# Row maxima added in PSUM by matmuls, second pass one stage behind the scores, and a new order at the end of attention

**Profiler page.** The page is one execution under the profiler, slowest core; times in us unless marked ns, Lnnn a source line. Parts: engine busy times, 40 slices in busy tenths (PEclk is TensorE's granted clock), DMA queues, the critical chain, the costliest instruction groups (busy, mean ns, idle before and its releaser), DMA issues.

```text
span 180.6 us, 3192 instructions; the slowest of 8 cores (177.9 to 180.6 us)
## 1 busy us (share of the span) xinstructions
PE 161.3 (89%) x1204; PEld 118.2 (65%) x1204; DVE 137.7 (76%) x292; ACT 110.5 (61%) x152; POOL 55.8 (31%) x35
## 2 busy tenths in 40 slices
PE   7896998998499989989899877999999999999960
PEld 7755885644235445445445356899999999888840
DVE  4066596687638889889737798969999999999262
ACT  1102046697987999999986696458659644454000
POOL 8200235991186855647665002000000000000011
PEclk9999999999958999999999999999999999999997
DMA  5999999999999888999992030000000000000003
GB/s 122 209 259 319 335 332 326 277 220 331 289 335 252 255 240 301 266 308 303 324 337 110 0 101 17 4 0 0 0 4 0 0 4 4 0 0 0 0 0 116
DMA packets 9999, 28.45 MB, mean 157 GB/s; under 512 B 1280, under 2 KB 3328, under 8 KB 9856
## 3 DMA queue, kind: packets, MB, share of 16 engines
q1 hardware_dynamic: 9264, 27.79, 50.9%
q10 hardware_dynamic: 720, 0.46, 1.2%
HBM read 26.94 MB, written 0.52 MB: 152 GB/s over the span
## 4 chain that ended last, share of the span: by engine, by line
PE 65%; ACT 13%; DMA 7%; DVE 6%; issue 5%; SPq 1%; POOL 1%; POOLq 0%; ACTq 0%; DVEq 0%
PE PS L941 11%; PE PS L942 11%; PE PS L943 11%; DMA wqT<-wq 7%; PE PS L737 6%; ACT sg L316 5%; ACT Pt L372 5%; PE PS L715 4%; PE PS L762 4%; PE PS L847 4%; PE PS L822 3%; PE PS L811 3%; PE PS L796 3%; PE PS L723 2%; PE PS L812 1%
## 5 line engine op out<-in xcount | busy, mean ns | idle before, releaser
L283 POOL TENSOR_TENSOR ring<-ring,base 128x1024 f32<-128x1024 f32 x19 | 44.6, 2355 | 30.0 <-DMA ring<-ws 23.6
L546 DVE CUSTOM_DVE_ANT_0 masked<-PS,mk 128x256 bf16<-128x256 f32 (+1 forms) x64 | 33.1, 547 | 11.4 <-PE PS L762 11.3
L941 PE MATMUL PS<-XH,WH 128*128 128x256 f32 x112 | 31.8, 284 | 0.4 <-DVE XL L660 0.4
L942 PE MATMUL PS<-XL,WH 128*128 128x256 f32 x112 | 31.7, 283 | 0.0
L943 PE MATMUL PS<-XH,WL 128*128 128x256 f32 x112 | 31.7, 283 | 0.0
L591 DVE SCALAR_TENSOR_TENSOR base<-sg,coef,base 128x1024 f32<-128x1024 int8 x21 | 27.7, 1328 | 0.0
L289 POOL TENSOR_TENSOR rstd<-var,expo 128x1 f32<-128x1 f32 x4 | 2.7, 667 | 76.7 <-DVE var L636 76.7
L622 DVE TENSOR_TENSOR WL<-base,WH 128x1024 fp32r<-128x1024 f32 x21 | 25.4, 1212 | 0.0
L423 ACT ACTIVATE WH<-base 128x1024 fp32r<-128x1024 f32 x21 | 21.9, 1053 | 4.9 <-DVE base L591 3.6
L372 ACT ACTIVATE Pt<-PS 128x768 f32<-128x768 f32 (+1 forms) x24 | 20.2, 879 | 3.0 <-PE PS L812 2.8
L941 PEld LDWEIGHTS PS<-XH,WH 128*128 128x128 f32 x112 | 21.5, 192 | 0.6 <-issue 0.6
(11 more groups left out here) (89 smaller groups left out, 260.4 us busy)
## 6 DMA issues: line engine op xcount, KB each, us to landing
base<-bs SPq DMA_DIRECT2D x21, 512.0 KB, 11.0
ring<-ws SPq DMA_DIRECT2D x21, 512.0 KB, 7.1
xT<-xt SPq DMA_DIRECT2D x2, 512.0 KB, 7.9
wqT<-wq SPq DMA_DIRECT2D x2, 512.0 KB, 13.7
woT<-wo SPq DMA_DIRECT2D x1, 1024.0 KB, 10.2
Qs<-parts SPq DMA_DIRECT2D x6, 128.0 KB, 8.1
y<-x SPq DMA_DIRECT2D x1, 512.0 KB, 8.3
out<-y SPq DMA_DIRECT2D x2, 256.0 KB, 2.1
```

The source lines that it names most:

```text
L283: pool.tensor_tensor(ring[c % RING][:], ring[c % RING][:], base(c), ALU.subtract).then_inc(diff_out, 1)
L546: least = dve.tensor_tensor_reduce(masked[:, n % 2, c], PS[:, n % 2, c], mk1[:, S - keys:S], -1.0, -MASKED, ALU.add, ALU.min, negM[:, g % ...
L941: pe.matmul(to, sH, mH, start=first, stop=False)
L942: pe.matmul(to, sH, mL, start=False, stop=False)
```

**Timings so far.**

| | us |
|---|---|
| median of 3 executions | 182.39 (181.51 to 182.97) |
| the profiled execution, own time | 183.0 |
| its span, slowest core (all cores) | 180.6 (177.9 to 180.6) |
| PE, PEld busy | 161.3, 118.2 |
| DVE, ACT, POOL busy | 137.7, 110.5, 55.8 |

**Task.**

```python
x = layernorm(x + attn(x))          # x: (4, 512, 512) f32
x = layernorm(x + ffn(x))
# attn: 32 query heads, 8 key/value heads, head size 16, rope, causal
#   logits = where(causal, q k^T * HD**-0.5, finfo.min); softmax(logits) @ v; out @ Wo.T
# ffn, 512 -> 1792 -> 512:
#   W = base + mean(|w - base|) * sign(w - base), for each of w1, w2, w3
#   (silu(x @ W1.T) * (x @ W3.T)) @ W2.T
```

**Change tried.** The maxima are no longer laid out as rows and copied. The turned maxima (4 heads by 256 queries) are split into two parts in `mT`, and in each second pass one matmul per head and key tile, whose weights are a column of `sel` read 128 times over, adds them in PSUM. The second pass runs one stage behind the scores and PV two stages behind, all remaining picks are made in the first stage, and the order at the end is new. One absolute sum (chunk 15) goes from VectorE to ScalarE, and x is loaded behind chunk 16 instead of 14.

```diff
@@ -39,22 +39,19 @@
 KROWS = len(Q_PARTS) * HD
-MROWS = KROWS + 2
+LOW = 32
 NC = F // P // 2
 CW = 2 * D
 RING = 5
-LAG = 2
+LAG = 1
 DIFFS_ON_VECTOR = (19, 20)
-WO_AFTER, X_AFTER = 13, 14
+WO_AFTER, X_AFTER = 13, 16
 U1 = [(0, 0, 2), (0, 2, 2)] + [(1, h, 1) for h in range(GH)]
 N1, N2 = len(U1), 3
-UNITS = [("rows", 0)]
-for _g in range(NKV):
-    UNITS += [("pass", _g, 0), ("pass", _g, 1)] + [("rows", _g + 1)] * (_g + 1 < NKV) + [("pass", _g, 2)]
 STAGES = NKV + LAG + 1
-ABS_ON_VECTOR = {1, 3, 5, 7, 9, 11, 13, 15}
+ABS_ON_VECTOR = {1, 3, 5, 7, 9, 11, 13}
 CHUNKS_AT = {0: (0,), 1: (1, 2), 2: (3, 4), 3: (5, 6), 4: (7, 8), 5: (9, 10), 6: (11, 12), 7: (13, 14)}
@@ -122,9 +119,9 @@
     masked = new("masked", [P, 2, S], BF16)
-    negM = new("negM", [P, 2, 3, GH, QT], F32)
-    mH, mT = new("mH", [2 * GH * QT, P], BF16), [new(f"mT{i}", [2 * GH * QT, P], BF16) for i in range(2)]
-    less = new("less", [2 * GH * QT, 1], F32)
+    negM = new("negM", [P, 2, QT, GH], F32)
+    mT = new("mT", [LOW + GH, 2, Q], BF16)
+    sel = new("sel", [LOW + GH, GH], BF16)
     rden = new("rden", [P, QT, GH], F32)
@@ -192,9 +189,9 @@
-    def unit_count(*unit):
-
-        return UNITS.index(unit) + 1
+    def unit_count(g, u):
+
+        return N2 * g + u + 1
...
@@ -355,7 +352,7 @@
             def exp_unit(g, u):
-                n = unit_count("pass", g, u)
+                n = unit_count(g, u)
                 bank = unit_bank(n)
@@ -377,37 +374,22 @@
-            def copy_rows(g):
-                n = unit_count("rows", g)
-                bank = unit_bank(n)
-                act.wait_ge(unit_done, n)
-                act.activation(Qs[KROWS:MROWS, GH * g:GH * (g + 1), :].rearrange("p n q -> p (n q)"),
-                               flat[KROWS:MROWS, 512 * bank:512 * (bank + 2)], ACT.Copy).then_inc(unit_out, 1)
-
-            for st in range(STAGES):
+            for n in range(9, len(PICKS)):
+                copy_pick(n)
+            sign_abs(0)
+            for st in range(1, NKV + 1):
                 g2, g3 = st - LAG, st - LAG - 1
                 todo = CHUNKS_AT.get(st, ())
-                if st == 0:
-                    copy_pick(9)
-                if st == 1:
-                    for n in range(10, len(PICKS)):
-                        copy_pick(n)
-                if 0 <= g3 < NKV - 2:
+                for c in todo[:1]:
+                    sign_abs(c)
+                exp_unit(g2, 0)
+                exp_unit(g2, 1)
+                if g3 >= 0:
                     o_copy(g3)
-                if 0 <= g2 < NKV:
-                    exp_unit(g2, 0)
-                if g3 == NKV - 2:
-                    o_copy(g3)
-                if 0 <= g2 < NKV:
-                    exp_unit(g2, 1)
-                if 0 <= st - 1 < NKV:
-                    copy_rows(st - 1)
-                if 0 <= g2 < NKV:
-                    exp_unit(g2, 2)
-                if g3 == NKV - 1:
-                    o_copy(g3)
-                for c in todo:
+                exp_unit(g2, 2)
+                for c in todo[1:]:
                     sign_abs(c)
+            o_copy(NKV - 1)
@@ -465,6 +447,8 @@
+            dve.tensor_tensor(sel[:], idb[0:LOW + GH, 0:GH], idb[0:LOW + GH, LOW:LOW + GH], ALU.add).then_inc(patterns, 1)
+
             def abs_sum(c):
...
@@ -544,18 +524,17 @@
                     least = dve.tensor_tensor_reduce(masked[:, n % 2, c], PS[:, n % 2, c], mk1[:, S - keys:S], -1.0, -MASKED, ALU.add,
-                                                     ALU.min, negM[:, g % 2, 1, h + i, t:t + 1])
+                                                     ALU.min, negM[:, g % 2, t, h + i:h + i + 1])
                 least.then_inc(p1_free, 1)
             def copy_max(g):
-                turned = PS[0:2 * GH * QT, BANK_M, 0:P]
+                turned = PS[0:GH, BANK_M, 0:Q]
                 dve.wait_ge(max_turned, g + 1)
                 if g >= 2:
-                    dve.wait_ge(unit_done, unit_count("rows", g - 2))
-                dve.wait_ge(chain, link(dve.tensor_copy(mH[:], turned)))
-                dve.scalar_tensor_tensor(out=mT[g % 2][:], in0=mH[:], scalar=less[:], in1=turned, op0=ALU.mult, op1=ALU.add
-                                         ).then_inc(max_copied, 1)
+                    dve.wait_ge(unit_done, unit_count(g - 2, N2 - 1))
+                dve.wait_ge(chain, link(dve.tensor_copy(mT[0:GH, g % 2], turned)))
+                dve.tensor_tensor(mT[LOW:LOW + GH, g % 2], turned, mT[0:GH, g % 2], ALU.subtract).then_inc(max_copied, 1)
@@ -605,9 +584,7 @@
             copy_max(NKV - 1)
-            normalise(NKV - 3)
             sums(0, 2)
-            abs_sum(15)
             copy_on(KT - 2)
@@ -771,10 +748,8 @@
                 free_turns(turned_before)
-                both = negM[:, g % 2].rearrange("p a h t -> p (a h t)")
-                for a in range(2):
-                    last = pe.matmul(PS[0:2 * GH * QT, BANK_M, 0:P], both[:, GH * QT * a:GH * QT * (a + 2)], idf[:],
-                                     start=(a == 0), stop=(a == 1))
+                for t in range(QT):
+                    last = pe.matmul(PS[0:GH, BANK_M, P * t:P * (t + 1)], negM[:, g % 2, t], idf[:], start=True, stop=True)
                 last.then_inc(max_turned, 1)
@@ -788,34 +763,27 @@
-            def unfold_rows(g):
-
-                bank = next_bank(unit_count("rows", g))
-                pe.wait_ge(max_copied, g + 1)
-                for j in range(GH * QT):
-                    last = pe.matmul(PS[KROWS:MROWS, bank + j // 4, P * (j % 4):P * (j % 4 + 1)],
-                                     idb[0:2 * GH * QT, j:j + GH * QT + 1:GH * QT], mT[g % 2][:], start=True, stop=True,
-                                     tile_position=(0, KROWS))
-                last.then_inc(unit_done, 1)
-
             def pass2(g, u):
-                bank = next_bank(unit_count("pass", g, u))
+                bank = next_bank(unit_count(g, u))
                 if u == 0:
-                    pe.wait_ge(unit_out, unit_count("rows", g))
+                    pe.wait_ge(max_copied, g + 1)
+                    pe.wait_ge(patterns, 2 * len(Q_PARTS) + 1)
                 for t in ((0,), (1,), (2, 3))[u]:
                     w, banks = pt_cols[t], 2 if t < 2 else 1
                     heads = GH // banks
                     for i in range(banks):
                         to = PS[:, bank + (i if u < 2 else t - 2), 0:heads * w].rearrange("p (h q) -> p h q", h=heads)
                         h = GH * g + heads * i
-                        pe.matmul(to, Ks[0:MROWS, g, P * t:P * (t + 1)], Qs[0:MROWS, h:h + heads, OWN * t:Q], start=True, stop=False)
+                        pe.matmul(to, Ks[0:KROWS, g, P * t:P * (t + 1)], Qs[0:KROWS, h:h + heads, OWN * t:Q], start=True, stop=False)
+                        for n in range(heads):
+                            pe.matmul(to[:, n], sel[:, heads * i + n:heads * i + n + 1].broadcast_to([LOW + GH, P]), mT[:, g % 2, OWN * t:Q], start=False, stop=False)
                         last = pe.matmul(to[:, :, 0:OWN], mk2[:], idb[:, 0:OWN].unsqueeze(1).broadcast_to([P, heads, OWN]),
                                          start=False, stop=True)
                 last.then_inc(unit_done, 1)
             def pv(g, t):
-                pe.wait_ge(unit_out, unit_count("pass", g, min(t, 2)))
+                pe.wait_ge(unit_out, unit_count(g, min(t, 2)))
                 if t == 0 and g:
@@ -859,69 +827,59 @@
                     pass1(st, u)
-                    if st < 2:
-                        pick_rows(4 + N1 * st + u)
+                    if st == 0:
+                        pick_rows(4 + 2 * u)
+                        pick_rows(5 + 2 * u)
                     if st == 0 and u < 2:
                         project_v(2 + u)
                 score(0)
                 if g3 >= 0:
-                    pv(g3, 2)
-                    pv(g3, 3)
+                    pv(g3, 0)
                 if st:
                     turn_max(st - 1, turned)
                     turned = (max_copied, st)
                 score(1)
-                if g2 >= 0:
-                    pass2(g2, 0)
+                if g3 >= 0:
+                    pv(g3, 1)
                 if g3 >= 2 and g3 % 2 == 0:
                     turn_on(g3 // 2 - 1, turned)
                     turned = (on_copied, g3 // 2)
                 score(2)
                 if g2 >= 0:
-                    pass2(g2, 1)
+                    pass2(g2, 0)
+                if g3 >= 0:
+                    pv(g3, 2)
                 score(3)
                 if g2 >= 0:
-                    unfold_rows(st - 1)
+                    pass2(g2, 1)
+                if g3 >= 0:
+                    pv(g3, 3)
                 score(4)
+                if g2 >= 0:
+                    pass2(g2, 2)
                 if g3 >= 0:
                     turn_o(g3, turned)
                     turned = (o_norm, g3 + 1)
-                if g2 >= 0:
-                    pass2(g2, 2)
-                    pv(g2, 0)
```

(33 more changed lines are left out.)

**Estimate beforehand.** The prediction took TensorE, with VectorE just behind, to bound steady stages at 6.8 to 7.0 us, winning nothing there. Gains at the ends gave 182.4 - 0.5 - 1.3 = 180.6 us, range 178.0 to 183.4.

**After the run.** Slower: a run takes 7.1% more time than it did.

The changed kernel takes 195.03 us (median of 4, 194.62 to 195.32) against 182.22 us for the kernel before (median of 4, 181.51 to 182.97): 1.071 times as long, 95% interval 1.065 to 1.076. Forecast was 180.6 us. Medians are of all executions, while the ratios with an interval leave out those in which one die ran at a lower clock than the other.

What follows compares the result with a forecast made beforehand.

Steps and rivals of the forecast that it cites:

- The added work on TensorE: Second pass, per group: sixteen matmuls, 2,560 columns at 0.11 us per 256, 64-column ones at least half that; about 1.2 us.
- A period of 6.8 to 7.0 us: Steady stages: TensorE gains 0.65 us on about 6.2 us and becomes the bound, with VectorE just behind.
- The move off ScalarE: Steady stages: the 1.02 us row copy leaves ScalarE, which falls to about 5.8 us; these stages win nothing.
- The order: Steady stages: the 6.8 to 7.0 us came from the engines' work, with no term for the new order.
- The start: First stages: 1.3 us of scores and 0.5 us of turning leave; slow stage filled, 6.3 us; last maxima 0.5 us earlier.
- The tail: End: loses one group's second pass, an unfolding and part of a PV, gains one set of added rows; wins about 1.3 us.
- The slower rival: Stages: score banks in lock step plus transfer wait make each 7.3 us, 183.4 us in all; chance of slower 0.19.

**Why the prediction was wrong.**

The forecast was 180.6 us, with 178.0 to 183.4 as range; measured were 195.03.

The main cause of the outcome: the matmuls that add the maxima read 36 rows, between matmuls that read 96 and 128. Each time TensorE goes from one to the other it loses about 0.10 us, in and out; in the trace the load of the next weights begins only with its own matmul, though the load engine is idle. There are six blocks of them in each of eight groups, 6 × 8 × 0.20 = 9.6 us of the 12.8 us that the kernel became slower. With the low part of the maxima at partition 64, so that the same matmuls read 68 rows and do the same work, the kernel became 8.1 us faster in the old order (192.36 to 184.22 us) and 9.7 us faster in the new one with PV moved (190.62 to 180.96 us).

The 9.7 holds some 3 us of a lower clock on the slowest cores, so it comes near 9.6 in part by luck. A fairer measure is core 0 from the first turning of the maxima to the first feed-forward matmul, where the clock of its stages was full in every kernel but the one before:

| kernel | 36 rows | 68 rows |
|---|---|---|
| the change | 84.6 us | 75.2 us |
| the change with the PV pieces moved ahead | 80.2 us | 73.3 us |
| the old order, maxima added in PSUM | 82.3 us | 74.0 us |
| the kernel before (one stage of 11.1 us, at a clock of 0.69) | 77.0 us | |

The rows are worth 7.0 to 9.3 us there. That less than 9.6 comes out is probably because VectorE is nearly full then: with both mends it is busy 6.4 of every 7.0 us.

The trace agrees here with the Trainium skill, page TensorEngine Tiling (Array Packing), section Key Properties, by which "Changing tiling mode (not just tile) drains the TensorE". Its section Tiling Modes lists row tiles of 64 and of 32 rows beside the full 128; 36 rows fit into a tile of 64 and 68 into neither. That a matmul of 36 rows changes the mode by itself is inferred here, not shown. The runs show that the cost is there at 36 and gone at 68; no number between was tried.

The steps of the forecast, one by one:

- **The added work on TensorE, put at 1.2 us a group: this step failed.** 2,560 columns at 0.11 us per 256 are 1.1 us, and that much was right: with 68 rows each added matmul takes its columns and no more (0.22 us for 512). Charging those of 64 columns double was not needed, as four of them take 0.11 us. What was left out was the passage between forms, another 1.2 us a group. The rate had been read from a row in which all neighbours read 96 or 128 rows, and was taken to hold for 36. A sign was in the trace before: the eight unfolding matmuls, of 16 rows and 1,024 columns, took 0.53 us and not 0.44.
- **A period of 6.8 to 7.0 us, bound by TensorE.** The engine was right, the size was not: 8.7 and 9.2 us in turn. With 68 rows and PV moved the stages take 6.91 and 7.42 us in turn, mean 7.16, still over the range.
- **The move off ScalarE wins nothing in steady stages.** This held: ScalarE fell to 6 us a stage and waited.
- **The order was taken as free inside a stage: the second step that failed.** It costs in two ways. Four separate PV blocks (the products with V) to a stage, where the kernel before has three, cost 0.24 us each to enter and leave. And only 1.1 us of work stand between the turning of O and that of the maxima, which share a bank, so TensorE waits 0.54 us for VectorE. At 36 rows a steady stage takes 0.9 us more than in the old order, 0.91 by these prices. Moving the PV pieces alone, with all else as in the change, won 3.9 us (194.54 to 190.62).
- **The start.** The first stage was expected to end about 2 us sooner with its single group of scores, and the one behind it to be filled so that the clock holds. The first half held: TensorE was through its picks at 38.8 us instead of 41.9. The first maxima were turned at 39.1 us instead of 36.7, as all twelve picks now stand ahead. The second half held on five cores, where the stage behind took 7.4 us at full clock; it was forecast at 6.3 us and took 11.0 in the kernel before. On the three others, the slowest among them, the clock was 0.71 to 0.77 and the stage took 9.1 to 9.6 us. What made the clock fall on these three alone is open. The last maxima were turned at 102.2 us instead of 89.0, and not 0.5 us earlier.
- **The tail was to win 1.3 us.** From the turning of the last maxima to the first feed-forward matmul the kernel before takes 25.0 us and the changed one 24.3: 0.7 us, the sign right, with one group's added matmuls still at their high price in it.
- **The slower rival** was named as stages of 7.3 us through the two score banks and the transfers, 183.4 us. It was another mechanism and far too small. DMA fell to 0.7 or 0.8 of its time in steady stages, and TensorE did not wait for it there.

The two causes, with the low clock that three cores had beside them, account for the loss: with 68 rows and PV moved the kernel takes 0.992 times the time of the one before, 1.7 us less. That this is the size of the forecast is luck. The five steady stages still take 35.6 us instead of 34.4, and the first maxima are turned 1.4 us later. Won are 3.9 us in the two stages behind the first turning (13.9 us instead of 17.9). There the kernel before has TensorE wait 2.5 us for ScalarE before it lays out the maxima as rows, and a clock of 0.74 in that stage. The old order with the maxima added in PSUM has no such stage either (7.0 us instead of 11.0), so this gain belongs to the new way of subtracting and not to the new order.

**What to carry to other kernels.**

Price a small matmul by what stands on both sides of it, not by its columns. Reading 36 rows, or writing 32 columns, among full-size ones cost 0.10 to 0.14 us for each passage here; padding the operand with zero rows so that it reads 68 was free, and putting such matmuls together pays even if the order looks worse. In the trace the sign is a weight load that begins with its own matmul after idle time on PEld, and a matmul ahead of it that is longer by its starts than its columns allow.

When a second pass is moved nearer to the first, count the independent work that is left between two users of one PSUM bank: 1.1 us of it was too little to hide a turning and its normalisation.

**What the runs showed of the hardware that was not expected.**

- Going from 96 rows to 36 and back cost 0.09 to 0.10 us each way, whether two or four matmuls stood between; from 96 to 68 nothing (0.21 against 0.31 us for the same 512 columns).
- At 68 rows the next weights are loaded while the scores ahead still run: the load begins at 73.20 us, with the scores' matmul, and its own matmul at 73.41. At 36 rows both begin together, at 77.62.
- Matmuls of 64 columns are not dearer than their columns: four of 68 rows took 0.11 us, as one of 256 columns does.
- The clock can fall on some cores and not on others of one execution: three of eight had 0.71 to 0.77 in the stage behind the picks, and five 1.00, after a wait of TensorE of some 0.6 us on either.
- Weights read 128 times over from one column load as others do: 96 to 98 ns in the records, where the others of the second pass have 96 to 100, and hidden at 68 rows.
- PV's pieces of 32 output columns cost 0.10 us to enter and 0.14 to leave in the starts.
- Two chips differ: the kernel before took 182.2 to 182.6 us on two occasions and 187.7 on another. On that chip the granted clock of the other kernels' feed-forward part had 8 instead of 9 tenths in most slices, and the part took 70.2 instead of 66.6 us, for example in the old order with 68 rows:

```profile
PEclk9999889999999999999999999998888899889998
```
